# Joined local attention layers: fewer norm chunks between the last units, one v product, eight shift transfers

**Profile.** The page is one execution under the profiler, slowest core; times in us unless marked ns, Lnnn a source line. Parts: engine busy times, 40 slices in busy tenths (PEclk is TensorE's granted clock), DMA queues, the critical chain, the costliest instruction groups (busy, mean ns, idle before and its releaser), DMA issues. The chain is left out here.

```text
span 5423.3 us, 196981 instructions
## 1 busy us (share of the span) xinstructions
PE 4861.9 (90%) x79590; PEld 3202.4 (59%) x79590; DVE 3687.2 (68%) x5907; ACT 3516.7 (65%) x7828; POOL 2962.3 (55%) x3685
## 2 busy tenths in 40 slices
PE   3888879998999899988999899989999778798997
PEld 1333357774777557764777467765776434575674
DVE  2777757873888467865888378756877344794983
ACT  3566668873888468864888378855887333673763
POOL 0000058881888368863888188845887000781870
PEclk7899999999999999999999999999999988899999
DMA  2100021110111111110111011110111000110110
GB/s 88 36 26 25 9 67 40 39 39 21 42 39 40 32 31 39 39 31 29 43 40 39 23 40 40 39 38 25 40 39 36 22 1 28 38 35 15 37 33 32
DMA packets 164458, 188.68 MB, mean 35 GB/s; under 512 B 49615, under 2 KB 117356, under 8 KB 162156
## 3 DMA queue, kind: packets, MB, share of 16 engines
q1 hardware_dynamic: 163564, 176.13, 12.1%
HBM read 41.60 MB, written 8.39 MB: 9 GB/s over the span
## 5 line engine op out<-in xcount | busy, mean ns | idle before, releaser
L906 POOL TENSOR_TENSOR arena<-arena 128x1024 f32<-128x1024 f32 x384 | 904.9, 2356 | 15.0 <-issue 5.5
L651 PE MATMUL psum<-arena 128*128 128x512 f32 x1536 | 747.7, 610 | 56.1 <-DVE arena L840 32.7
L912 POOL TENSOR_TENSOR arena<-arena,att_rinv 128x1024 f32<-128x1024 f32 x384 | 730.5, 1902 | 55.9 <-POOL arena L906 1.3
L823 ACT ACTIVATE arena<-psum 64x256 f32<-64x256 f32 x1536 | 581.1, 378 | 256.7 <-PE psum L733 241.6
L528 POOL TENSOR_TENSOR arena<-arena,att_scale_qk 128x352 f32<-128x352 f32 x64 | 56.8, 926 | 1171.0 <-PEq L2303 596.5
L866 DVE TENSOR_REDUCE att_den<-arena 128x8 f32<-128x512 f32 x384 | 263.4, 686 | 433.3 <-ACT arena L800 433.3
L742 PEld LDWEIGHTS psum<-arena 128*128 128x128 f32 x3072 | 400.9, 191 | 174.9 <-issue 174.9
L848 DVE TENSOR_REDUCE att_ssq<-arena 128x16 f32<-128x1024 f32 x384 | 464.3, 1209 | 54.7 <-ACT arena L769 54.4
L840 DVE TENSOR_TENSOR arena<-psum,arena 128x512 f32<-128x512 f32 x768 | 490.5, 680 | 0.0
L917 POOL TENSOR_TENSOR arena<-arena,att_rden 128x512 f32<-128x512 f32 x384 | 400.7, 1044 | 151.6 <-DVE att_rden L869 151.6
L1837 DVE TENSOR_REDUCE arena<-psum 128x1 f32<-128x512 f32 (+3 forms) x768 | 380.1, 550 | 137.7 <-PE psum L1740 112.1
(11 more groups left out here) (207 smaller groups left out, 10590.8 us busy)
## 6 DMA issues: line engine op xcount, KB each, us to landing
arena<-arena SPq DMA_DIRECT2D x768, 64.0 KB, 2.0
arena<-arena SPq DMA_DIRECT2D x1536, 32.0 KB, 1.9
arena<-arena SPq DMA_DIRECT2D x128, 128.0 KB, 2.3
arena<-parts SPq DMA_DIRECT2D x384, 32.0 KB
arena<-in_L_wqkv SPq DMA_DIRECT2D x6, 1536.0 KB, 6.3
xres<-xa SPq DMA_DIRECT2D x32, 256.0 KB, 2.3
parts<-arena SPq DMA_DIRECT2D x16, 384.0 KB, 2.9
arena<-in_L_wo SPq DMA_DIRECT2D x6, 512.0 KB, 7.3
```

Of the source, the lines that this page charges most:

```text
L651: mm = nc.tensor.matmul(ps[:, side, :], s.h[:, tile % NT, :], att.wqkv[:, at:at + GW], start=True, stop=True, skip_group_check=True)
L823: ins = nc.scalar.activation(dst, src, ACT.Copy)
L906: nc.gpsimd.tensor_tensor(flat(s.qkr[:, n % 2, :, :]), flat(s.cos[:, :, :]), flat(s.sin[:, :, :]), ALU.add).then_inc(s.s_rotated, 1)
L912: nc.gpsimd.tensor_tensor(qk, qk, s.rinv[:, :].unsqueeze(2).to_broadcast([P, 2 * GH, HD]), ALU.mult).then_inc(s.s_normalised, 1)
```

**Starting point.**

| | us |
|---|---|
| median of three runs | 5425.61 (5424.62 to 5426.44) |
| the profiled execution's own time, its span | 5425.12, 5423.3 |
| busy: TensorE / VectorE / ScalarE / GpSimd | 4861.9 / 3687.2 / 3516.7 / 2962.3 |
| q and k products, line 651 (4 records a unit) | 747.7 busy, 0.610 each |
| v products, line 715 (8 records a unit) | 417.8 busy, 0.393 each |
| output copies, line 823 (4 a unit) | 581.1 busy, 0.378 each |
| sum of weights, line 866 / their division, line 917 | 0.686 / 1.044 each |

**Task.**

```python
for i in range(DEPTH):      # L0: 6 layers, 16 heads of 64, window 32; L1: 2 layers, 8 heads, window 64
    x = attn_layer(shift_tokens(x), Wqkv[i], q_scale[i], k_scale[i], Wo[i]) + x
    x = ffn_layer(shift_tokens(x), ln_g[i], ln_b[i], W1[i], b1[i], W2[i], b2[i]) + x
# attn_layer: q, k, v = x @ Wqkv; q and k normalised and rotated;
# a block of `window` queries sees its own block and the block before it;
# softmax, values, then @ Wo
# ffn_layer: layer norm, x @ W1 + b1 = (a, gate), (a * gelu(gate)) @ W2 + b2
```

**Change tried.** At a layer's end, the first two norm chunks are still started before the last units; the other six now come behind all of them, on four turning and four returning banks in place of two and one. The v product of a unit is one of 128x512, in token order over the partitions; eight transfers (six before) bring the values to the partitions where they are used, with three buffers. Keys lie in block order with the last block repeated in front, so that the block before always comes first. The network's buffers move in SBUF, its value product comes ahead of the gate product, and it waits for at least six chunks.

```diff
-            for b in range(2):
-                for p in range(2):
-                    at = (2 * G + g) * GW + p * GW // 2
-                    mm = nc.tensor.matmul(ps[HD * p:HD * (p + 1), 2, b * GW // 2:(b + 1) * GW // 2], s.h[:, tile % NT, HD * b:HD * (b + 1)],
-                                          att.wqkv[:, at:at + GW // 2], start=True, stop=True, skip_group_check=True)
-            mm.then_inc(s.s_v_projected, 1)
+            at = (2 * G + g) * GW
+            nc.tensor.matmul(p_v, s.h[:, tile % NT, :], att.wqkv[:, at:at + GW], start=True, stop=True,
+                             skip_group_check=True).then_inc(s.s_v_projected, 1)
...
-            for slot in range(2):
-                at = k_place(tile, g, slot)
-                ins = nc.scalar.activation(s.kt[:, at:at + 256].rearrange("p (i c t) -> p c i t", i=2, c=4), src[:, :, :, slot, :], ACT.Copy)
+            src = p_kt.rearrange("p (c b t) -> p c b t", c=4, b=NB)
+            at = k_place(tile, g, 0)
+            if tile % NT == NT - 1:
+                last = s.kt[:, s.KEYS * g:s.KEYS * g + P].rearrange("p (c t) -> p c t", c=4)
+                nc.scalar.activation(last, src[:, :, NB - 1, :], ACT.Copy)
+            ins = nc.scalar.activation(s.kt[:, at:at + GW].rearrange("p (b c t) -> p c b t", b=NB, c=4), src, ACT.Copy)
...
-            done(sp, s.s_values_weighted, n - 2)
+            done(sp, s.s_values_weighted, n - 3)
             for p in range(2):
-                first, second = slice(HD * p, HD * p + 32), slice(HD * p + 32, HD * (p + 1))
-                sp.dma_start(s.vs[first, k % 2, :, :, :], s.vt[first, k, :, :, :]).then_inc(signal, 16)
-                sp.dma_start(s.vs[second, k % 2, 1, :, :], s.vt[second, k, 0, :, :]).then_inc(signal, 16)
-                sp.dma_start(s.vs[second, k % 2, 0, :, :], s.vt[second, before, 1, :, :]).then_inc(signal, 16)
+                both, prior, own = (slice(HD * p + lo, HD * p + hi) for lo, hi in ((0, HD), (0, 32), (32, HD)))
+                other = HD * (1 - p)
+                sp.dma_start(s.vt[both, n % 3, :, :], s.vn[other:other + HD, k, p, :, :]).then_inc(signal, 16)
+                sp.dma_start(s.vs[both, n % 3, 1, :, :], s.vn[32:P - 32, k, p, :, :]).then_inc(signal, 16)
+                sp.dma_start(s.vs[own, n % 3, 0, :, :], s.vn[0:32, k, p, :, :]).then_inc(signal, 16)
+                sp.dma_start(s.vs[prior, n % 3, 0, :, :], s.vn[P - 32:P, before, p, :, :]).then_inc(signal, 16)
...
         def pe_body(pe, k):
+            pe_value(pe, k + 1)
             pe_gate(pe, k + 2)
-            pe_value(pe, k + 1)
             pe_down(pe, k - 1)
...
-    ... turned_banks=(0, 1) * 4, back_banks=run.free_banks,
+    ... turned_banks=(0, 1, 2, 4) * 2, back_banks=(5, 6, 7, 3, 5, 6, 3, 3),
...
-    ... chunk_ready=lambda eng, n: eng.wait_ge(norm.s_out, CH * layer + n + 1))
+    ... chunk_ready=lambda eng, n: eng.wait_ge(norm.s_out, CH * layer + max(n + 1, 6)))
...
                         n.pe_turn(pe, 0)
                         n.pe_turn(pe, 1)
-                        for i in range(3):
+                        for i in range(4):
                             run.pe(pe, layer, UNITS + i)
-                            n.pe_turn(pe, 2 * i + 2)
-                            n.pe_back(pe, 2 * i)
-                            if i < 2:
-                                n.pe_turn(pe, 2 * i + 3)
-                                n.pe_back(pe, 2 * i + 1)
-                        run.pe(pe, layer, UNITS + 3)
-                        n.pe_turn(pe, 7)
-                        n.pe_back(pe, 5)
+                        for c in range(2, CH):
+                            n.pe_turn(pe, c)
+                            n.pe_back(pe, c - 2)
                         n.pe_back(pe, 6)
```

More of the change, by code:

```diff
@@ L26 @@
 ARENA = 27 * 1024
-FFN_AT = ARENA - 5 * HALF
+FFN_AT = SCRATCH - 9 * HALF // 2
 LEAD = 4
@@ L194, in pe_back @@
             done(pe, s.s_out, earlier(back_banks, n))
-            if back_ready and n == 0:
+            if back_ready and n == 3:
                 back_ready(pe)
@@ L269, in dve_scale @@
                                     ALU.mult).then_inc(s.s_un, 1)
[L271 to L279, removed]
         def pool_edges(pool):
@@ L291, in pool_edges @@
                 nc.gpsimd.tensor_copy(s.edge[:, seq, 1:P], buf[:, at:at + P - 1]).then_inc(s.s_edge, 1)
-        return NormProgram(pe_turn, pe_back, act_body, act_write, dve_body, pool_edges)
+        return NormProgram(pe_turn, pe_back, act_square, act_guess, act_write, dve_sum, dve_newton, dve_scale, pool_edges)
     def phase(self, kind, terms=None, src=None, gain=None, bias=None, out=None, out_at=0, out2=None, sp_work=None):
@@ L321, in _ @@
                 for n in range(-2, CH + 1):
-                    run.act_body(act, n)
+                    run.act_guess(act, n + 1)
+                    run.act_square(act, n + 2)
+                    run.act_write(act, n - 1)
             @block.vector
@@ L326, in _ @@
                 for n in range(-1, CH):
-                    run.dve_body(dve, n)
+                    run.dve_newton(dve, n)
+                    run.dve_sum(dve, n + 1)
+                    run.dve_scale(dve, n)
         m.phase_end()
-NormProgram = namedtuple("NormProgram", "pe_turn pe_back act_body act_write dve_body pool_edges")
+NormProgram = namedtuple("NormProgram", "pe_turn pe_back act_square act_guess act_write dve_sum dve_newton dve_scale pool_edges")
 class Ffn:
@@ L343, in __init__ @@
         self.u, at = m.carve(FFN_AT, [HC[0], 3, HALF])
-        self.gate, at = m.carve(at, [HC[0], 2, HALF])
+        even, at = m.carve(at, [HC[0], HALF])
+        assert at <= SCRATCH
+        odd, _ = m.carve(ARENA - HALF, [HC[0], HALF])
+        self.gate = even, odd
         self.s_load = m.sem("ffn_loaded")
@@ L417, in act_gate @@
             done(act, s.s_u, k - 2)
-            nc.scalar.activation(s.gate[0:HC[c], k % 2, :], p_gate[0:HC[c], :], func, bias=s.vec[0:HC[c], 6 + c:7 + c]).then_inc(s.s_gate, 1)
+            nc.scalar.activation(s.gate[k % 2][0:HC[c], :], p_gate[0:HC[c], :], func, bias=s.vec[0:HC[c], 6 + c:7 + c]).then_inc(s.s_gate, 1)
         def dve_gated(dve, k):
@@ L427, in dve_gated @@
             done(dve, s.s_down, k - 3)
-            nc.vector.scalar_tensor_tensor(s.u[0:HC[c], c, :], p_value[0:HC[c], :], s.vec[0:HC[c], 3 + c:4 + c], s.gate[0:HC[c], k % 2, :],
+            nc.vector.scalar_tensor_tensor(s.u[0:HC[c], c, :], p_value[0:HC[c], :], s.vec[0:HC[c], 3 + c:4 + c], s.gate[k % 2][0:HC[c], :],
                                            ALU.add, ALU.mult).then_inc(s.s_u, 1)
@@ L538 @@
     W = 32
+    KEYS = (1 + NT * P // W) * P
     BLOCKS = P // 32
@@ L544, in __init__ @@
         top = att.tables_end
[L545 to L549, removed]
+        self.kt, top = m.carve(top, [P, self.G * self.KEYS + P])
+        self.vn, top = m.carve(top, [P, self.U, 2, 4, HD])
+        self.vt, top = m.carve(top, [P, 3, 4, HD])
+        self.vs, top = m.carve(top, [P, 3, 2, 4, HD])
+        assert top <= ARENA - HALF
         self.h, at = m.carve(0, [P, self.NT, P])
@@ L590, in __init__ @@
         self.s_v_copied = sem("unit_v_copied")
-        self.s_v_shifted = [[sem(f"unit_v_shifted{layer}_{i}") for i in range(2)] for layer in range(6)]
+        self.s_v_shifted = [[sem(f"unit_v_shifted{layer}_{i}") for i in range(3)] for layer in range(6)]
         self.s_values_weighted = sem("unit_values_weighted")
@@ L602, in program @@
         H2 = HD // 2
-        SHIFTS = 16 * 6
+        SHIFTS = 16 * 8
         ps = m.psum
@@ L632, in shifted @@
                 layer, u = divmod(n, UNITS)
-                eng.wait_ge(s.s_v_shifted[layer][u % 2], SHIFTS * (u // 2 + 1))
+                eng.wait_ge(s.s_v_shifted[layer][u % 3], SHIFTS * (u // 3 + 1))
         def k_place(tile, g, block):
-            b = (tile * NB + block) % (NT * NB)
-            return 1024 * g + 512 * (b % 2) + 128 * (b // 2)
+            return s.KEYS * g + P * (1 + (tile * NB + block) % (NT * NB))
         def pe_qk(pe, n):
@@ L687, in pe_scores @@
                 for b in range(NB):
-                    even, odd = (b, b - 1) if b % 2 == 0 else (b - 1, b)
-                    at, to = k_place(tile, g, even), k_place(tile, g, odd)
-                    step = to - at
+                    at = k_place(tile, g, b) - P + 32 * c
                     for p in range(2):
                         rows = slice(HD * p, HD * (p + 1))
-                        keys = s.kt[rows, at + 32 * c:at + 32 * c + 2 * step].rearrange("p (s x) -> p s x", s=2)[:, :, 0:32]
+                        keys = s.kt[rows, at:at + 2 * P].rearrange("p (s x) -> p s x", s=2)[:, :, 0:32]
                         mm = nc.tensor.matmul(ps[32 * b:32 * (b + 1), 5 + p, HD * c:HD * (c + 1)], s.qt[rows, c, 32 * b:32 * (b + 1)], keys,
@@ L730, in pe_values @@
                         rows, out = slice(HD * p, HD * (p + 1)), slice(HD * (b % 2), HD * (b % 2 + 1))
```

(82 more changed lines are left out.)

**Estimate beforehand.** The prediction took TensorE to set the pace of the L0 units; 30 us from units, 84 from six L0 layer ends and 20 from two L1 layers made about 130 us less: 5295 us, range 5230 to 5370.

**Effect.** The kernel now needs 2.8% less time.

The changed kernel takes 5270.76 us (median, 5255.23 to 5277.51) against 5425.11 us before: ratio 0.9716, 95% interval 0.969 to 0.9742, 154 us less. The profiled execution took 5277.51 us, its span is 5275.7 us.

A forecast was written before the change was run, and what follows sets the result against it.

The forecast's parts named there:

- the main term: End of a layer: late chunks on four banks bring the network sooner, 84 us in six L0 layers, 20 in two L1.
- 20 us for the last units alone: End of an L0 layer: the last units' chain, run alone, ends some 20 us after the norm's start at 1208.40.
- 22 us for the six late chunks until the network: End of an L0 layer: six chunks on four banks at 3.4 us each, 20 us, then 2 us until the network.
- 14 us saved in an L0 layer and 10 in an L1 layer: Layer ends: 42 us in place of 55.8 in each L0 layer, 14 less; 10 less taken for each L1 layer.
- a sum of 134: The whole forecast: 30 us from units, 84 from L0 layer ends, 20 from L1, given as about 130 us.
- 0.15 us a unit for one wide v product in place of four: L0 units on TensorE: one full v product frees 0.15 us a unit, at most 58 us; half counted, 30 us.
- a loop over ScalarE and VectorE: L0 units: in every second unit this loop sets the next query/key product, so only half the v gain counts, 30 us.
- one more key copy in half of the units: L0 units on ScalarE: an added copy in half of the units, a reason to count only half the gain, 30 us.
- The eight transfers: L0 units, DMA queue: eight DMAs at 0.59 us need 4.7 us of the queue per unit, which fits.
- the prediction's way to a slower kernel: DMA queue: at 1.0 us an issue it needs 8.0 us a unit, about 5630 us in all; slower given 0.03.

**Why the prediction was right, and where its sum was off.**

The prediction said 5295 us, 130 us less; the kernel took 5270.8 us, 154 us less. The direction and the main term, fewer waits at a layer's end with four banks in place of two, were right. One term was missing, and the sum came as near as it did partly because two errors, a term left out and a term too large, stood against each other.

**Main cause: the banks into which the norm's chunks are turned at the end of a layer.** Before, eight chunks shared two turning banks, so a turn on TensorE waited until VectorE had scaled the chunk two before it, and that scaling stood in VectorE's order behind the sum of the chunk between. From the first turn to the network that took 55.8 us in the first layer and 431.1 us in all eight; after the change 43.9 and 339.5 us, 91.6 us less. With the new order kept but two turning banks and one returning bank, it took 427.2 us again and the kernel 5359.6 us. With four turning banks and still a single returning bank, nothing else changed, it took 337.0 us and the kernel 5268.5 us, 91 us less. So the turning banks give nearly the whole of it and, beside four of them, more returning banks nothing. The new order by itself gave nothing either: the old order with the old banks took 428.9 us, the new order with the old number 427.2 us. It did take away the 8.2 us that TensorE waited in the first layer for the write out of the one returning bank; with two turning banks that was worth nothing. What the order does, by the code, is to make the banks free: in L0 two of the four hold v and the keys while units still run. The four banks were not tried in the old order.

**The size of that term.** The prediction counted 20 us for the last units alone and 22 us for the six late chunks until the network, 14 us saved in an L0 layer and 10 in an L1 layer, 104 us. In the first layer they took 22.6 and 21.3 us; the L0 layers saved 11.9 us on average and the L1 layers 9.5 and 11.0 us, 91.6 us. Each part came within 3 us; the term was 12 us too large.

**The missing term: the order of the network's products.** The prediction left it out, although the diff puts the value product ahead of the gate product. It is worth 3.9 to 4.5 us in each of the first five L0 layers; all the network's stretches together fell by 29.7 us. With the gate product first again and all else as changed, they rose from 531.5 to 559.0 us and the kernel took 5295.8 us, 25 more. That the forecast missed by 24 us is not this term alone: 12 us too much for the norm stood against it, 4 us came from rounding a sum of 134 to 130, and the rest is small. The network is bound by TensorE in the middle, 2.58 us a step in either order, so nothing was to be gained there; the gain is at both ends. At the start ScalarE must load its table (1.28 us) and apply the first gate before the second gate product can run. With the gate first one product is done by then, with the value first two. Two further waits, for ScalarE after the first steps and for VectorE at the last step, fall from 1.54 to 0.68 us and from 1.51 to 0.66 us. Together that is about 2.6 us, three products of 0.86 us, which is the difference between the gate-first layers of 69.7 us and the 67.0 us of the changed kernel. The gate-first layers of 71.4 to 71.6 us have 1.8 us more. In these three the granted clock was 0.73 to 0.74 over the network's first 12.6 us, a mix of 1.2 and 2.4 GHz; in the two of 69.7 us it was 0.90. With the value first a low clock there costs little: in the changed kernel one layer begins with ten slow records (6.37 us for ten, granted clock 0.87), yet its stretch is 67.3 us; with the old end of a layer and the new product order the clock was 0.86 to 0.90 in the first five layers and the stretches 67.1 to 67.3 us. So the clock by itself does not make the 4.4 us; where the order leaves TensorE waiting, it adds to them.

**The units.** The prediction took 0.15 us a unit for one wide v product in place of four and counted half of it, 30 us, because in every second unit a loop over ScalarE and VectorE sets the pace and ScalarE, it said, makes one more key copy in half of the units. Measured: 468.3 to 463.1 us for the 64 units of a layer, 31 us in six layers. That the two agree is partly luck: v gave less, and the key copies, counted as a cost, are not more than before. The starts of the query/key products in four successive units show both (mean step in us, six L0 layers, without the first and last units of each):

| kernel | unit 1 | unit 2 | unit 3 | unit 4 |
|---|---|---|---|---|
| before | 7.27 | 7.42 | 7.30 | 7.47 |
| v in four quarter products | 7.26 | 7.44 | 7.30 | 7.32 |
| changed | 7.16 | 7.44 | 7.18 | 7.31 |
| changed, without the repeated key block | 7.16 | 7.26 | 7.19 | 7.31 |

The v product and the transposes behind it start 1.93 us ahead of the next step, 2.04 before: 0.11 us freed, not 0.15. Only 0.04 of it lies in the product, which took 0.97 us there and not the 0.86 of a query/key product; 0.07 lies in the transposes behind it. In 64 units 0.11 us would be 7.0 us. With v in four products again the stretch was 466.4 us, so 3.3 us came through: about half, as the prediction reasoned, in units 1 and 3, where TensorE sets the pace. That is 20 us in six layers.

The other 1.9 us lie in unit 4, which fell from 7.47 to 7.32 us without the wide product. The prediction's key copies fit this, read the other way: before, ScalarE copied the keys in two instructions in every unit; after, it uses one, and in half of the units a second one of 128 columns for the repeated block. So it makes one copy less in half of the units and as many in the others. Leaving the second one out as well (the first block of every second tile then sees wrong keys) took unit 2 from 7.44 to 7.26 us, the stretch to 460.4 us and the kernel to 5250.6 us, 20 us less. That the missing copy shortens unit 4 too is likely; no kernel changed the key copies alone against the kernel before, and the third buffer and the new transfers came with them.

**The eight transfers.** They fit, as predicted. Most of their issues still took 0.59 to 0.60 us, but one in seven took longer, up to 1.87 us; the mean from 900 to 1100 us was 0.68 us (0.67 before), 5.4 us a unit and not the 4.7 of the prediction. In these 200 us the queue waited for the copy of v (line 809) in every unit (waiting line, what it waited for, us in total, times, longest):

```profile
SPq L926 <- ACT arena L809: 39.5, 27, 2.4
```

That is 1.5 us of slack in a unit of 7.24 us. A mean of 1.0 us an issue, the prediction's way to a slower kernel, did not come.

**What to carry to other kernels.**

Where a pipeline of several engines in fixed order shares PSUM banks, count for each bank how long it is held, and look at which wait names the step that frees it: here two more turning banks saved 88 to 91 us, and three more returning banks beside them nothing, although the trace before showed waits for both. An order of work can be worth nothing by itself and still be what frees the banks. When a diff swaps two instructions in a loop that is bound by one engine, price its first and last rounds too: here a product moved ahead of a wait took no extra time.

**What the runs showed of the hardware.**

Small VectorE instructions with both inputs in SBUF were held up while GpSimd worked. In the changed kernel GpSimd scales its tables for the next layer during the late chunks (before, at 1266.42, after the norm), and the three steps of the reciprocal root of those chunks grew (timeline of VectorE and GpSimd):

```profile
1240.16 0.16 DVE L257 SCALAR_TENSOR_TENSOR arena<-arena 128x4 f32<-128x4 f32 x1
...
1242.78 0.85 DVE L257 SCALAR_TENSOR_TENSOR arena<-arena 128x4 f32<-128x4 f32 x1
```

```profile
1241.80 7.11 POOL L525 TENSOR_TENSOR arena<-arena,att_scale_qk 128x352 f32<-128x352 f32 x8 [15.63 <-DMA att_scale_qk<-in_L_scale_qk]
```

From 0.16 to 0.85 us, near the 0.926 us of one GpSimd instruction; all six steps that fell into the 7.11 us took 0.53 to 0.85 us. The scaling of a chunk (line 268), which has one input in PSUM, took 0.69 us beside GpSimd's work and without it. In the last L0 layer, which has no tables to scale, all 18 steps of the late chunks took 0.15 to 0.16 us, and its norm stretch was 41.1 us against 43.3 to 43.9 us in the first four layers. But the fifth, with five of its steps held up, took 41.7 us, so how much of that difference is due to this is not shown. The Trainium skill, page "SBUF — State Buffer", section "SBUF: two separate sides", says that VectorE with two SBUF inputs and a GpSimd instruction that reads SBUF share a port pair that one of them holds for a whole instruction; this trace agrees, with 0.85 beside 0.926 us. A kernel with the scaling moved elsewhere was not run.

Four v products of half the columns and half the rows took 1.02 us until the transposes start (8 records at 1008.30, the transposes at 1009.32, in the kernel with v in quarters), one of full size 0.97 us: cutting it had cost 0.05 us, and another 0.06 us in the transposes behind it (1.02 against 0.96 us).
